# Second expert bias written into the output bank by ScalarE before a tile's products

**Trace summary.** How to read it: one execution, slowest core, us unless ns; L and a number is a source line. 1 busy time by engine, 2 the same in 40 slices (tenths; PEclk the granted TensorE clock), 3 DMA queues, 4 the chain that set the end, 5 groups by cost and what they waited for, 6 DMA issues and landing times.

```text
span 475.8 us, 12259 instructions
## 1 busy us (share of the span) xinstructions
PE 443.5 (93%) x4213; PEld 304.3 (64%) x4213; DVE 345.6 (73%) x861; ACT 276.9 (58%) x716; POOL 166.2 (35%) x168
## 2 busy tenths in 40 slices
PE   8799999999999999999999999797999999999970
PEld 4355468756457865556876544776866787888840
DVE  4946657796866788685779688998588875555476
ACT  3554657446548526655744565573766777777730
POOL 1330133050033122022305002234556876777641
PEclk9989999999999999999999999999999999999995
DMA  8911000216220041640021612636123257222656
GB/s 321 376 43 46 0 2 3 85 49 218 91 93 0 0 132 60 204 135 0 3 93 44 217 51 86 256 139 253 47 65 119 81 138 267 72 87 80 199 176 251
DMA packets 20417, 54.51 MB, mean 115 GB/s; under 512 B 3365, under 2 KB 9774, under 8 KB 19600
## 3 DMA queue, kind: packets, MB, share of 16 engines
q1 hardware_dynamic: 16336, 43.34, 25.7%
q0 software_dynamic: 3744, 9.47, 6.8%
q10 hardware_dynamic: 288, 1.05, 0.6%
HBM read 37.00 MB, written 17.76 MB: 115 GB/s over the span
## 4 chain that ended last, share of the span: by engine, by line
PE 68%; DVE 16%; issue 5%; DMA 4%; ACT 3%; POOL 1%; DVEq 1%; ACTq 0%; POOLq 0%
PE pj L1532 14%; PE pair L1532 12%; PE op L1819 8%; PE pj L1791 2%; DMA picked<-wch,dst_row 2%; PE tpA L1921 2%; PE ov L1827 2%; PE pair L1921 2%; DMA cst<-rows,src_row 2%; PE pair L1911 2%; PE sc L1754 2%; PE pj L1911 2%; PE sc L1532 2%; PE sc L1637 2%; PE pair L1798 1%
## 5 line engine op out<-in xcount | busy, mean ns | idle before, releaser
L1532 PE MATMUL pj<-up,up_f 128*128 128x512 f16 x240 | 59.7, 385 | 4.8 <-DVE rope L981 3.5
L720 ACT ACTIVATE p<-sc,nm 128x128 f32<-128x128 f32 (+1 forms) x128 | 41.9, 342 | 36.1 <-DVE nm L1357 35.7
L1532 PE MATMUL pair<-up,up_f 128*128 128x512 f16 x240 | 58.5, 380 | 0.5 <-DVE down L1361 0.5
L516 POOL DMA_INDIRECT cst<-rows,src_row x39 | 48.4, 1240 | 22.1 <-issue 7.1
L527 POOL DMA_INDIRECT picked<-wch,dst_row x39 | 40.6, 1041 | 24.4 <-issue 9.2
L1532 PEld LDWEIGHTS pj<-up,up_f 128*128 128x128 f16 x240 | 22.7, 99 | 33.5 <-ACT up_f L557 3.4
L1532 PEld LDWEIGHTS pair<-up,up_f 128*128 128x128 f16 x240 | 23.3, 98 | 28.8 <-DVE rope L981 1.5
L461 POOL TENSOR_TENSOR rstd<-veps,nhalf 128x4 f32<-128x4 f32 (+1 forms) x13 | 12.7, 974 | 80.8 <-DVE veps L818 80.3
L1819 PE MATMUL op<-wch,outs 128*128 128x256 f16 x240 | 40.3, 273 | 0.0
L470 POOL TENSOR_TENSOR up<-rope 128x512 f32<-128x512 f32 x8 | 13.1, 1644 | 58.6 <-DVE rope L981 47.3
L1819 PE MATMUL op<-wcl,outs 128*128 128x256 f16 x120 | 32.7, 273 | 0.0
(11 more groups left out here) (298 smaller groups left out, 1121.9 us busy)
## 6 DMA issues: line engine op xcount, KB each, us to landing
raws<-in_staged SPq DMA_DIRECT2D x12, 512.0 KB, 5.5
split<-halved SPq DMA_DIRECT2D x12, 512.0 KB, 3.8
down<-split SPq DMA_DIRECT2D x4, 1024.0 KB
rows<-row SPq DMA_DIRECT2D x4, 528.0 KB
small<-in_x SPq DMA_DIRECT2D x4, 512.0 KB, 3.6
up<-in_ctx SPq DMA_DIRECT2D x4, 512.0 KB, 4.8
v<-in_w SPq DMA_DIRECT2D x2, 1024.0 KB, 9.2
resid<-outs SPq DMA_DIRECT2D x4, 512.0 KB
```

What stands on the lines that cost most here:

```text
L516: pool.indirect_dma_start(got[s], None, rows[0:known * L], bass.IndirectOffsetOnAxis(src_row[:, t:t + 1], 0), bounds_check=known * L - 1, ...
L720: last = act.activation((p2[:, 0], p2h)[s][:, i, :], logit(s)[:, i, :], ACT.Exp, bias=nm2[:, s, i:i + 1], scale=1.0, accum_out=sum2[:, s, ...
L1532: last = pe.matmul(out, w(c), v(c), start=(i == 0), stop=(i == len(terms) - 1))
```

**Starting point.**

| what | value |
|---|---|
| time, median of 3 runs | 475.4 us (475.14 to 477.97) |
| span of the profiled execution | 475.8 us |
| its own time | the page gives only its span |
| TensorE busy | 443.5 us, 93% |
| VectorE busy | 345.6 us, 73% |
| ScalarE busy | 276.9 us, 58% |
| GpSimd busy | 166.2 us, 35% |
| chain that ended last | TensorE 68%, VectorE 16%, issue 5%, DMA 4%, ScalarE 3% |
| granted clock, 340 to 460 us | 1.00 of full speed |

**Reference program.**

```python
logits = silu(t @ rw1 + rb1) @ rw2 + rb2
vals, idx = top_k(logits, 2)
w = softmax(masked, axis=1)                       # zero outside the top two
eh = silu(einsum('td,edh->teh', t, ew1) + eb1)    # D=256 -> H=512
eo = einsum('teh,ehd->ted', eh, ew2) + eb2        # H=512 -> D=256
y = t + einsum('te,ted->td', w, eo)               # t: 2048 tokens
```

**Modification.** The left and right halves of the second layer now accumulate in the same 256 columns: each of the four hidden blocks takes three products of 256 columns. The bias is loaded in fp32, broadcast to all partitions (1 MB, in the place of the cross attention's shares), and ScalarE writes it, scaled, into the output bank ahead of the products, which all accumulate (`start=False`). Two products of zeros set the two banks up once. The write for a tile waits until VectorE has weighed the tile that used the bank before. VectorE's weighing is one operation. The small loads, the splitting of the bias and the one-hot matrix go.

```diff
-        p2, pn2, pT2 = (sb(n, [P, 2, 4, P]) for n in ("p2", "pn2", "pT2"))
+        shares = sb("shares", [P, 3, 2, 4, P])
+        p2, pn2, pT2 = (shares[:, k] for k in range(3))
...
+        b2s = shares[:, 0:2].rearrange("p s c a k -> p (s c a k)")
...
-            sp.dma_start(b2f, eb2).then_inc(small_in, 16)
-            sp.dma_start(pick, pick_expert).then_inc(small_in, 16)
             sp.wait_ge(sc_full[0], SC[0] * (G - 1) + 5)
             sp.wait_ge(sc_full[1], SC[1] * (G - 1) + 4)
             for i in range(4):
                 sp.dma_start(down[:, 2 * i:2 * i + 2], split[:, 2 * i:2 * i + 2]).then_inc(split_in, 16)
-            sp.wait_ge(b2_lo, 1)
-            sp.dma_start(b2[E:2 * E, :], b2l[0:E, :]).then_inc(b2_lo_in, 16)
+            sp.wait_ge(tpA_full, TPA * (G - 1) + 7)
+            sp.wait_ge(blocks_turned, 4 * G)
+            sp.dma_start(b2s, eb2.rearrange("(a e) d -> a (e d)", a=1).broadcast_to([P, E * D])).then_inc(b2_in, 16)
             sp.wait_ge(wrow2, G)
             sp.dma_start(rows_t[G - 1], row[:].bitcast(U32)).then_inc(row_out, 16)
...
+            def seed(t):
+                if t == 0:
+                    act.wait_ge(b2_in, 16)
+                if t < BANKS:
+                    act.wait_ge(zeroed, t + 1)
+                else:
+                    act.wait_ge(y_free, t - BANKS + 2)
+                copy(yb[t % BANKS][:, 0:D], b2s[:, bass.ds(expert[t] * D, D)], MID * UP).then_inc(seeded, 1)
...
                 e = act.value_load(texp_i[0:1, bass.ds(column(t), 1)], min_val=0, max_val=E - 1)
+                expert.append(e)
...
-            for t in range(TILES + 1):
-                if t > 0:
+            for t in range(TILES + BANKS):
+                if 0 < t <= TILES:
                     silu(t - 1)
+                if t >= BANKS:
+                    seed(t - BANKS)
                 if t == 0:
                     last_high(1)
                 if t + 2 < TILES:
                     take(t + 2)
...
-                dve.tensor_scalar(ys[s], y[:, 0:D], g[:], None, ALU.mult).then_inc(y_part, 1)
-                dve.wait_ge(y_part, t + 1)
-                dve.scalar_tensor_tensor(out=ys[s], in0=y[:, D:2 * D], scalar=g[:], in1=ys[s],
-                                         op0=ALU.mult, op1=ALU.add).then_inc(y_free, 1)
+                dve.tensor_scalar(ys[s], y[:, 0:D], g[:], None, ALU.mult).then_inc(y_free, 1)
...
                 pe.wait_ge(h_lo, t + 1)
+                pe.wait_ge(seeded, t + 1)
                 for m in range(MC):
                     at = e * (2 * MC * D) + m * 2 * D
-                    pe.matmul(y[:], hTh[q][:, m, :], down_rows[:, bass.ds(at, 2 * D)],
-                              start=(m == 0), stop=False, skip_group_check=True)
-                    pe.matmul(y[:, 0:D], hTl[q][:, m, :], down_rows[:, bass.ds(at, D)],
-                              start=False, stop=False, skip_group_check=True)
+                    for h, w in ((hTh, 0), (hTh, D), (hTl, 0)):
+                        ins = pe.matmul(y[:, 0:D], h[q][:, m, :], down_rows[:, bass.ds(at + w, D)], start=False,
+                                        stop=(m == MC - 1 and h is hTl), skip_group_check=True)
                     if then is not None:
                         addresses(then, m)
-                pe.matmul(y[:, 0:D], pick[:, bass.ds(e * P, P)], b2, start=False, stop=True,
-                          skip_group_check=True).then_inc(y_full, 1)
+                ins.then_inc(y_full, 1)
...
                 if t == LAG:
                     pe.wait_ge(split_in, 64)
-                    pe.wait_ge(b2_lo_in, 16)
...
                 if t == 2:
                     last_hidden(1)
+                    for y in yb:
+                        pe.matmul(y[:, 0:D], still[:, 0:P], still[:, 0:D], start=True, stop=True, skip_group_check=True)\
+                            .then_inc(zeroed, 1)
```

More of the change, by code:

```diff
@@ L105, in decoder @@
                        "late"))
-    eb1, eb2, pick_expert = (a[k] for k in ("eb1", "eb2", "pick_expert"))
+    eb1, eb2 = a["eb1"], a["eb2"]
     rows = nc.dram_tensor("rows", [B * L, ROW // 2], U32, kind="Internal").ap()
@@ L293, in decoder @@
         room = Room(halved[:].bitcast(F32))
-        b1, b2f, b2, b2l = room.cells(E * MC), room.cells(D), room.cells(D, F16), room.cells(D, F16)
-        pick = room.cells(E * P, F16)
+        b1 = room.cells(E * MC)
+        b2s = shares[:, 0:2].rearrange("p s c a k -> p (s c a k)")
         hot_t = room.cells((JO + JN) * REST)
@@ L320, in decoder @@
         RANK_NEW, TABLE_NEW = USE + 8, USE + 9
-        small_in, b2_hi, b2_lo, b2_lo_in = (sem(n) for n in ("small_in", "b2_hi", "b2_lo", "b2_lo_in"))
+        small_in, b2_in, zeroed, seeded = (sem(n) for n in ("small_in", "b2_in", "zeroed", "seeded"))
         chain, counted, hot_t_done, pay_done, lanes_done = (
@@ L330, in decoder @@
             sem(n) for n in ("ht_full", "silu_done", "h_hi", "h_lo"))
-        y_full, y_free, y_part = sem("y_full"), sem("y_free"), sem("y_part")
+        y_full, y_free = sem("y_full"), sem("y_free")
         z0_in, z1_in = ([sem(f"z{k}_in{g}") for g in range(G)] for k in range(2))
@@ L709, in back @@
                     if not more and n == 10:
-                        act.wait_ge(small_in, 48)
-                        copy(b2, b2f, UP).then_inc(b2_hi, 1)
+                        act.wait_ge(small_in, 16)
                     if n >= 8:
@@ L761, in take @@
                      tp[:].bitcast(F16)[:, 0:4 * P].rearrange("p (j t c) -> p j c t", j=2, c=KC)).then_inc(tp_free, 1)
+            expert = []
+            def seed(t):
[6 more added lines that the diff above has]
+                copy(yb[t % BANKS][:, 0:D], b2s[:, bass.ds(expert[t] * D, D)], MID * UP).then_inc(seeded, 1)
             def silu(t):
@@ L1414, in back @@
                     targets(FULL, 0)
-                    dve.wait_ge(b2_hi, 1)
-                    dve.scalar_tensor_tensor(out=b2l[0:E, :], in0=b2f[0:E, :], scalar=UP, in1=b2[0:E, :], op0=ALU.mult,
-                                             op1=ALU.subtract).then_inc(b2_lo, 1)
                 dve.wait_ge(op_free, OP * (g + 1))
@@ L1991, in extra_data @@
     data["eb1"] = n["L0_ffn_eb1"].reshape(E, MC, P).transpose(2, 0, 1).reshape(P, E * MC)
-    data["pick_expert"] = np.repeat(np.tile(16.0 * np.eye(E), (2, 1)), P, axis=1).astype(np.float16)
-    data["pick_expert"] = np.concatenate([data["pick_expert"], np.zeros((P - 2 * E, E * P), np.float16)])
-    data["eb2"] = np.concatenate([n["L0_ffn_eb2"], np.zeros((P - E, D), n["L0_ffn_eb2"].dtype)])
+    data["eb2"] = n["L0_ffn_eb2"]
     data["disp"] = np.concatenate([
```

**Outcome.** The kernel now needs 0.72% more time.

| | before | after |
|---|---|---|
| time, median of 16 runs, us | 477.34 (474.84 to 480.33) | 480.44 (477.66 to 483.77) |
| ratio to before, 95% interval | | 1.0072 (1.005 to 1.0093) |
| profiled execution: span, us | 475.8 | 475.8 |
| the same execution's time, us | not listed | 477.66 |
| TensorE busy, us | 443.5 | 442.6 |

The kernel is slower by 0.7%; the medians differ by 3.1 us. The profiled execution of after is the fastest of its 16, so the two equal spans do not contradict this; the traces are compared by what happens in each tile, not by their ends. The distance of tiles is that between ScalarE's copies of two successive tiles' transposes; the last 17 copies, 16 distances, are taken, in these two traces those from about 402 us on, where no transfer holds the stage.

The account below looks back on a forecast made before the run. The prediction took TensorE's columns to bound most of the expert stage at 2.97 us a tile, and VectorE from 376 to 388 us. Sum: 475.4 - 2.5 (bias product) - 1.0 (VectorE) - 0.5 (end) = 471.4 us, range 467.5 to 476.

Parts of the forecast that it names:

- the forecast gain: Whole kernel: from 475.4 us, less 2.5, 1.0 and 0.5 us, to 471.4 us.
- That leaves 2.86 us a tile: TensorE, expert stage: pitch falls from 2.97 us a tile as the 256-column bias product goes and other columns stay.
- The bias product's 0.11 us a tile: TensorE, expert stage: 256 columns saved, about 0.11 us for about 23 tiles, 2.5 us in all.
- The weight loads: TensorE, second layer: rise from 9 to 12, 0.10 us each beside products of 0.11 us, should stay hidden.
- ScalarE's write: ScalarE, expert stage: new bias write of 256 columns, estimated at 0.42 us per tile.
- close to level but not binding: ScalarE: about 2.9 us a tile, level with TensorE's new pitch; two tiles of lead absorb a few hundredths.
- The gain of 1 us from VectorE: 376 to 388 us, where VectorE sets the pace: second operation of 0.48 us vanishes; 2.5 us possible, 1 us counted.
- The gain of 0.5 us at the end: After the last product: one VectorE weighing operation fewer saves 0.5 us.
- The strongest way to the slower side: ScalarE, waiting for VectorE before bias writes, takes 3.1 us a tile: about 480 us; slower by over 1%: 0.12.
- The bias load: 1 MB load after attention, TensorE's first use some ten microseconds later: expected hidden.

**Why the prediction was wrong.**

It forecast 471.4 us, in a range of 467.5 to 476, from 475.4; measured were 480.4 against 477.3 before, a ratio of 1.0072 (1.005 to 1.0093).

**The main cause.** TensorE's instruction queue became the limit of the expert stage. The second layer had one bank-wide product and one narrow product per hidden block, both at the same register address. It now has three narrow ones at two addresses: four more register operations of 32 ns a tile, and twelve products in place of nine. The weight load of the transposes behind them starts late, waiting for nothing that the profile shows (0.26 us in the mean, in each of 16 tiles; once before), and the tile takes 3.07 us in the mean in place of 2.97. With nothing but those four register operations gone (the low weights read at a fixed address), the changed kernel took 472.85 us where, on the same chip, it took 479.25 us unchanged, and the tile 2.88 us. The kernel before took 476.86 us beside them: 4.0 us more, as much as the forecast gain. The register operations alone are enough for the miss.

**The failed step** is "That leaves 2.86 us a tile". The prediction took the pace of a tile from TensorE's columns (those of the second layer stay, those of the bias product go) and from weight loads that stay hidden, and did not count what the queue has to work off between them. An estimate from the rows of the traces: 38 products with their loads at 0.056 us (the first layer's 1.34 us for 24), 8 fused register operations at 0.074, 10 plain ones at about 0.033, and the wait for the bias write at 0.051 make 3.10 us, against 2.87 us of columns (1.34 + 1.31 + 0.22); measured were 3.07. Before it was 35 x 0.056 + 8 x 0.074 + 6 x 0.033 and 0.060 for the bias product's address, 2.81 us, against 2.97 us of columns: hidden, with some 0.16 us to spare. With the four operations gone the sum is 2.97 us, and the stage ran at 2.88, so the sum is up to 0.1 us too high: it gives the order of the kernels and not their pitch. The 0.056 us is a bound, since the columns of a 128-column product take nearly as long by themselves. The Trainium skill (TensorE: Matmul & The Clock Gate, "Wait — 56ns, not 53.3ns?") has the same 56 ns for a 128-column product at 2.4 GHz, and puts the part above the columns to a fixed cost behind the decoding; this trace agrees on the size, at a granted clock of 1.00, which is that level. The Trainium skill (Advanced Engine Details and Errata, "Sequencer Loop") has engine instructions pushed into a queue, control instructions executed by the sequencer itself, and other instructions read and queued meanwhile. Here the register operations did hold back the products behind them: with four fewer the tile took 0.19 us less.

**The size of each term.** The bias product's 0.11 us a tile was right: with that product alone left out of the old kernel, a tile took 2.86 us and the kernel 0.995 (0.9913 to 0.9986) of its time, 2.3 us less between the medians, for a forecast of 2.5. The forecast took the gain for 23 of the 39 tiles. The weight loads did stay hidden: twelve products take 1.31 us. ScalarE's write, put at 0.42 us, took 0.37. ScalarE was rightly seen as close to level but not binding: with the four operations gone and the write kept, its waits for the transposes fell to 0.4 us in all from 402 to 446 us.

**The gain of 1 us from VectorE** at 376 to 388 us did not come. The tiles there were already 2.96 to 2.98 us apart before, TensorE's own pace, and with the bias product alone left out they came 2.86 us apart, with both of VectorE's weighing operations still in. So VectorE did not set the pace there, though the prediction took it to. After the change VectorE waits for TensorE there (timeline of VectorE after; start us, us, operation, in brackets the idle time before it and what ended it):
```profile
381.88 0.48 DVE L1315 TENSOR_SCALAR wch<-pair,gate 128x256 f32<-128x256 f32 x1 [0.37 <-PE pair L1931]
...
388.36 0.48 DVE L1315 TENSOR_SCALAR wch<-pair,gate 128x256 f32<-128x256 f32 x1 [1.35 <-PE pair L1931]
```
With its one operation and the shared columns put into the old kernel alone, the ratio was 1.0113 (1.0061 to 1.0165). Whether the one operation gains anything once the queue has room is not shown: with the four register operations gone the gain was 4.0 us, with the bias product alone left out of the old kernel 2.3 us, and the two intervals overlap.

**The gain of 0.5 us at the end** cannot be told. From the last copy of transposes to the first of the final additions it took 12.64 us before and 12.06 us after, but over the traces of all runs this stretch varies from 10.6 to 12.6 us, and in all but that of after the chain waits in it for a scatter, for 3.4 to 5.6 us. In the trace of after, two of the last three second layers wait for the bias write, by 1.07 and 0.71 us, and these writes lie on the chain that ended last: they come behind silu, which had itself waited. TensorE's last product ended at 462.62 us in place of 461.11. In these last tiles, then, the bias write was on the path; what it cost there was not separated.

**The strongest way to the slower side** was named as ScalarE taking 3.1 us a tile. The time it gave, about 480 us, and its tile are near the measured ones, but by another mechanism, so the nearness is luck: without the bias write at all the ratio was still 1.0053 (1.0016 to 1.009); that of the changed kernel was 1.0072 (1.005 to 1.0093) and, measured again, 1.005 (1.0013 to 1.0087). In the time, the bias write costs nothing that these runs can tell apart. In the tile it has a small share: 3.01 us without it, 3.07 with it, about the 51 ns that TensorE's wait for it takes in the queue.

**The bias load** of 1 MB was hidden: it landed 10.4 us after its issue at 320.6 us, and the first write came at 341.8 us.

Open is the split of the loss. Four register operations of 32 ns are 0.13 us; taking them away gave 0.19 us a tile in the mean (3.07 to 2.88), 0.16 us outside the sixth tiles. Why more than their duration comes back was not separated. The three added products were not tried alone either; the nearest runs are two with a full queue whose tiles differ by the bias product alone, 3.13 us with it and 3.01 us without: 0.12 us for one load and product and its register operation of 0.060 us, so about 0.06 us a product, an estimate. The every-sixth-tile loss coincides with the loading of the next word of six expert numbers in the same queue, which takes 0.30 us; before the change it hid behind the columns, and with the four register operations gone the sixth tile was only 0.08 us longer than the others. That this load is the cause was not tried.

**What to carry to other kernels.**

Where addresses come from registers, price TensorE's queue as well as its columns: products and loads, register operations, and their sum against the columns' time. Splitting a bank-wide product into two narrow ones keeps the columns and doubles the instructions and, with dynamic addresses, the address computations; by these runs it can pay only where the queue has room for them. Here the sign that it had not was an idle gap ahead of the same weight load in each tile, put down to "issue", time in which the engine waits for nothing that the profile shows. A wait for another engine's write is one more entry in the queue (here 51 ns).

**What the runs showed of the hardware.**

A plain register operation in TensorE's queue lasts 32 to 36 ns in the record, a fused one 60 or 74 ns, a wait for a semaphore by itself 51 ns, and the load of a register from memory 0.30 us. They do not count as busy time: the page shows TensorE at 93% before and after. In a stage whose queue is full, removing four of 32 ns from a 3.07 us tile brought the kernel from 479.25 to 472.85 us, 1.3%. Twelve loads and products of 256 columns behind each other took 1.31 us, 0.109 us each, with the load of 0.10 us wholly hidden.
